# The join between two stages of a vision tower reordered, and a weight scaling moved from VectorE to ScalarE

## The edit

Five things are changed, all in the attention phase. The scaling of the weight tile in the odd steps is done by ScalarE in place of VectorE. `sizes` measures a tile in every even step from step 4 on, in place of one in every step from step 18. The weight loads have two alternating semaphores in place of four, and a load waits for the one two before it. The joined stretch has another order of calls on TensorE, ScalarE and VectorE. The semaphores of the joined stretch are taken from the set of the attention steps, so that there is one set, cleared once, in place of two.

```diff
+class Part:
+    def __init__(self, sems, prefix):
+        self.sems, self.prefix = sems, prefix
+    def __getitem__(self, name):
+        return self.sems[self.prefix + name]
...
-            s, cl = Sems(nc, sub, "at"), Sems(nc, sub, "am")
+            s = Sems(nc, sub, "at")
+            cl = Part(s, "class_")
...
+                        if t > 1:
+                            sp.wait_ge(s[f"ffn{t % 2}"], landed(t - 2))
...
                     def integers(b, turn, k):
                         if k == 1:
+                            act.wait_ge(s["winv"], turn + 1)
+                            act.activation(raw, raw, ACT.Identity, bias=magic[:], scale=winv[:]).then_inc(s["qbig"], 1)
                             act.wait_ge(s["qbig"], turn + 1)
...
                     def sizes(b, turn, k):
-                        if b >= KT + 6:
-                            t = b - KT - 6
...
-                            size(t)
+                        if k == 0 and turn < SLOTS - 2:
+                            size(turn)
...
 VectorE, quantum:
+                            after(dve, s["qbig"], turn)
                             dve.reciprocal(winv[:], wsc[:]).then_inc(s["winv"], 1)
-                        else:
-                            dve.wait_ge(s["winv"], turn + 1)
-                            ts(raw, raw, winv[:], MAGIC, ALU.mult, ALU.add).then_inc(s["qbig"], 1)
...
 TensorE, joined stretch:
-                    class_values(0, 10)
-                    at(mean_x, B - 3)
+                    class_values(0, 6)
                     at(out_bias, B - 1)
                     at(out_a, B - 1)
                     at(out_b, B - 1)
+                    class_values(6, 12)
+                    at(mean_x, B - 3)
                     pe.wait_ge(cl["vec"], 1)
                     pe.matmul(class1[:, 0:4], onesr, vec, start=True, stop=True).then_inc(cl["spread"], 1)
-                    class_values(10, 18)
+                    class_values(12, 20)
                     at(mean_x, B - 2)
-                    class_values(18, B)
+                    class_values(20, B)
...
-                    org(4)
                     pe.wait_ge(cl["meanT"], 1)
...
                     last.then_inc(cl["qr"], 1)
-                    org(5)
+                    org(4)
+                    pe.wait_ge(cl["qrs"], 1)
+                    pe.matmul(m8[:B, 64:64 + EXPERTS], qr, w["keys"], start=True, stop=True).then_inc(cl["sr"], 1)
                     pe.wait_ge(cl["xlcTl"], 1)
                     base(0, 1)
-                    pe.wait_ge(cl["qrs"], 1)
-                    pe.matmul(m8[:B, 64:64 + EXPERTS], qr, w["keys"], start=True, stop=True).then_inc(cl["sr"], 1)
-                    base(1, 2)
-                    org(6)
-                    base(2, 4)
-                    org(7)
-                    base(4, 6)
+                    org(5)
                     pe.wait_ge(cl["er"], 1)
...
-                    base(6, 7)
+                    base(1, 2)
...
                     last.then_inc(cl["coeft"], 1)
-                    base(7, KT)
+                    base(2, 3)
+                    org(6)
+                    base(3, 4)
+                    org(7)
+                    base(4, KT)
...
 VectorE, joined stretch:
-                    at(stats_1, B - 2)
                     class_scale()
                     at(low_1, B - 3)
+                    at(stats_1, B - 2)
                     at(residual, B - 1)
```

More of the change, by code:

```diff
@@ L692, in attend_phase, with landed @@
             vnew, means = small[:, 256:256 + P + 2 * HEADS], qkv[:, 2, 0:KT]
+            def landed(t):
+                return 16 * sum(2 if KT <= i < KT + RT else 1 for i in range(t % 2, t + 1, 2))
             HB = T // HEADS
@@ L749, in ffn_in @@
                         t = b // 2
+                        if t > 1:
+                            sp.wait_ge(s[f"ffn{t % 2}"], landed(t - 2))
                         if t < KT:
-                            sp.dma_start(w["raw_org"][:, t, :], dram["org"][t * P:(t + 1) * P, :]).then_inc(s["org"], 16)
+                            sp.dma_start(w["raw_org"][:, t, :], dram["org"][t * P:(t + 1) * P, :]).then_inc(s[f"ffn{t % 2}"], 16)
                         elif t < KT + RT:
@@ L755, in ffn_in @@
                                              dram["down"][:, kt * P:(kt + 1) * P, :].rearrange("e p r -> p e r"))\
-                                  .then_inc(s["down"], 16)
+                                  .then_inc(s[f"ffn{t % 2}"], 16)
                         else:
@@ L762, in ffn_in @@
                                          dram["up"].rearrange("e r o -> (e r) o")[j * P:(j + 1) * P, :])\
-                              .then_inc(s["up" if j < 2 else "up2"], 16)
+                              .then_inc(s[f"ffn{t % 2}"], 16)
                     def bias_rows(b, turn, k):
@@ L841, in _ @@
                     sp.wait_ge(s["bo"], 16)
[L842 to L845, removed]
+                    sp.wait_ge(s["ffn0"], landed(SLOTS - 2))
+                    sp.wait_ge(s["ffn1"], landed(SLOTS - 1))
                     sp.wait_ge(cl["cls"], 16)
@@ L931, in mean_x @@
                         after(pe, s["mean"], b)
-                        if b == B - 3:
-                            pe.wait_ge(cl["pc"], 1)
                         for kt in range(KT):
@@ L987, in org @@
                         if kt == 0:
-                            pe.wait_ge(s["org"], 16 * KT)
+                            pe.wait_ge(s["ffn0"], landed(KT - 2))
+                            pe.wait_ge(s["ffn1"], landed(KT - 1))
                             pe.wait_ge(s["pT"], B)
@@ L1154, in size @@
                     def size(t):
+                        act.wait_ge(s[f"ffn{t % 2}"], landed(t))
                         after(act, s["size"], t)
@@ L1158, in sizes @@
                     def sizes(b, turn, k):
-                        if b >= KT + 6:
-                            t = b - KT - 6
-                            for first, name, count in ((0, "org", KT), (KT, "down", KT), (KT + RT, "up", 2)):
-                                if t == first:
-                                    act.wait_ge(s[name], 16 * count)
-                            size(t)
+                        if k == 0 and turn < SLOTS - 2:
+                            size(turn)
                     act.activation(wpair[:, 0], w["wqkv"][:, 0:2], ACT.Copy, scale=wscale[:, 0:1]).then_inc(s["whi"], 1)
@@ L1189, in _ @@
                     last.then_inc(cl["ze"], 1)
-                    act.wait_ge(s["up2"], 32)
                     size(SLOTS - 2)
@@ L1209, in _ @@
                     org(2)
-                    rest(3)
                     org(3)
@@ L1214, in _ @@
                     act.activation(carried["xlcTh"][:], xlct, ACT.Copy, scale=X_SCALE).then_inc(cl["xlcTh"], 1)
+                    rest(3)
                     org(4)
-                    rest(4)
-                    org(5)
-                    rest(5)
                     act.wait_ge(cl["nr"], 1)
                     act.activation(er, sr, ACT.Exp, bias=nr, scale=128.0 ** -0.5, accum_out=esum).then_inc(cl["ee"], 1)
+                    org(5)
+                    rest(4)
                     org(6)
+                    rest(5)
                     org(7)
@@ L1548, in _ @@
                     rest(2)
-                    org(2)
                     dve.wait_ge(cl["xlcT"], 1)
@@ L1555, in _ @@
                        .then_inc(cl["xlcTl"], 1)
-                    rest(3)
-                    org(3)
-                    org(4)
+                    org(2)
                     dve.wait_ge(cl["qr"], 1)
                     dve.tensor_copy(qr, m8[:, 32:64]).then_inc(cl["qrs"], 1)
-                    rest(4)
-                    org(5)
+                    org(3)
                     dve.wait_ge(cl["sr"], 1)
@@ L1570, in _ @@
                     dve.tensor_scalar(er, er, einv, None, ALU.mult).then_inc(cl["er"], 1)
-                    org(6)
-                    org(7)
+                    org(4)
                     dve.wait_ge(cl["ct"], 1)
                     dve.tensor_copy(ccT, m8[:EXPERTS, 96:96 + B]).then_inc(cl["cT"], 1)
-                    rest(6)
+                    org(5)
                     dve.wait_ge(cl["coeft"], 1)
@@ L1578, in _ @@
                                       U_SCALE / X_SCALE, None, ALU.mult)
+                    rest(4)
+                    org(6)
+                    rest(5)
+                    org(7)
+                    rest(6)
                     rest(7)
```

## What the kernel has to compute

```python
h = h + _L0_attn_ref(_layernorm(h, axis=-1), L0_attn_Wqk_w, ...)   # 8 heads of 16, softmax
h = h + _L0_ffn_ref(_layernorm(h, axis=-1), L0_ffn_W_org, L0_ffn_lora_down, L0_ffn_lora_up, ...)
h = h + _L1_attn_ref(_layernorm(h, axis=-1), L1_attn_eta)
h = h + _L1_ffn_ref(_layernorm(h, axis=-1), ..., w1, b1, w3, b3)
...
def _fake_quant_lastdim(x):          # of the weights w1 and w3, row by row
    s = jnp.max(jnp.abs(x), axis=-1, keepdims=True) / QMAX
    s = jnp.maximum(s, 1e-08)
    q = jnp.clip(jnp.round(x / s), -QMAX, QMAX) * s
    return q
...
base = jnp.einsum('bsi,oi->bso', x, W_org)
q = jnp.einsum('bi,ki->bk', x.mean(axis=1), Wq)
coeffs = jax.nn.softmax(jnp.einsum('bk,ek->be', q, lora_keys) / math.sqrt(K), axis=-1)
h = jnp.einsum('bsi,eir->bser', x, lora_down)
delta = jnp.einsum('be,bser,ero->bso', coeffs, h, lora_up)
```

## Where the time went without the edit

| | before |
|---|---|
| time, median of 3 runs | 1787.42 us (1785.7 to 1787.79) |
| profiled execution | 1784.11 us, span 1782.4 us |
| TensorE (PE) busy | 1651.1 us, 93% |
| VectorE (DVE) busy | 1435.5 us, 81% |
| ScalarE (ACT) busy | 815.0 us, 46% |
| 360 to 450 us, attention steps: PE, DVE, ACT busy | 87.91, 86.08, 75.43 of 90 us |
| 450 to 540 us, attention steps with `sizes`: PE, DVE, ACT busy | 86.83, 84.41, 81.04 of 90 us |
| 600 to 620, 620 to 640, 640 to 660 us, joined stretch: PE busy, granted clock | 17.10 us, 0.59; 19.29 us, 0.50; 16.10 us, 0.72 |

### Profiler output for the unedited kernel

The page is one execution under the profiler, slowest core; times in us unless marked ns, Lnnn a source line. Parts: engine busy times, 40 slices in busy tenths (PEclk is TensorE's granted clock), DMA queues, the critical chain, the costliest instruction groups (busy, mean ns, idle before and its releaser), DMA issues.

```text
span 1782.4 us, 35761 instructions
## 1 busy us (share of the span) xinstructions
PE 1651.1 (93%) x13931; PEld 1084.2 (61%) x13931; DVE 1435.5 (81%) x3037; ACT 815.0 (46%) x1338; POOL 171.7 (10%) x416
## 2 busy tenths in 40 slices
PE   2488889999999998999999999999999999999986
PEld 1377778888887765555565565555655655556532
DVE  7999779999999773778788787887887878878776
ACT  5699658888988540223323233232232332323321
POOL 1000022222222100000000000000000000000000
PEclk7689979999999769999999999999999999999989
DMA  1163658999988464324324234243242342423311
GB/s 50 36 179 95 140 151 231 246 244 243 256 239 216 143 154 110 74 60 88 92 66 106 65 73 103 59 94 82 65 107 64 79 98 62 109 66 67 89 36 39
DMA packets 349052, 203.83 MB, mean 114 GB/s; under 512 B 299360, under 2 KB 321136, under 8 KB 348944
## 3 DMA queue, kind: packets, MB, share of 16 engines
q1 hardware_dynamic: 348640, 202.25, 46.7%
q10 hardware_dynamic: 304, 0.13, 0.1%
HBM read 59.39 MB, written 71.64 MB: 74 GB/s over the span
## 4 chain that ended last, share of the span: by engine, by line
PE 57%; DVE 3%; issue 0%; DMA 0%; ACT 0%; POOL 0%; DVEq 0%; SPq 0%
PE tw_y L1762 6%; PE tw_y L1761 6%; PE tw_y L1760 6%; PE tw_h L1771 6%; PE tw_h L1839 6%; PE tw_ubank L1748 3%; PE tw_ubank L1750 3%; PE tw_ubank L1749 3%; PE tw_y L1827 3%; PE tw_y L1829 3%; PE tw_y L1828 3%; PE tw_r L1807 1%; PE tw_r L1803 1%; PE tw_r L1805 1%; PE tw_gram L1780 1%; PE tw_r L1804 1%
## 5 line engine op out<-in xcount | busy, mean ns | idle before, releaser
L1963 ACT ACTIVATE tw_q<-tw_yb 128x1024 bf16<-128x1024 f32 x32 | 33.8, 1058 | 430.5 <-DVE tw_yb L1658 430.5
L1990 POOL TENSOR_TENSOR tw_s<-tw_v,tw_mhalf 128x1 f32<-128x1 f32 x32 | 48.6, 1519 | 753.5 <-DVE tw_v L1669 753.5
L1839 PE MATMUL tw_h<-w_quant,tw_q2T 128*128 128x512 bf16 x512 | 118.5, 385 | 0.4 <-DMA tw_q2T<-tw_q 0.4
L1771 PE MATMUL tw_h<-w_quant,tw_qT 128*128 128x512 bf16 x512 | 115.7, 379 | 1.5 <-DVE tw_ob L2048 0.9
L1935 ACT ACTIVATE tw_hb<-tw_hb 128x1024 f32<-128x1024 f32 x32 | 33.8, 1057 | 156.8 <-DVE tw_hb L2082 156.8
L270 PE MATMUL tok_out<-w_ffn,tok_g 128*128 128x256 f32 x192 | 66.5, 432 | 37.4 <-DVE w_ffn L418 20.8
L2126 DVE TENSOR_SCALAR tw_sums<-tw_rrs 1x1 f32 (+1 forms) x32 | 4.5, 142 | 117.9 <-PE tw_ubank L1809 117.9
L1827 PE MATMUL tw_y<-w_ffn,tw_uTh 128*128 128x512 f16 x256 | 97.3, 380 | 0.0
L1760 PE MATMUL tw_y<-w_ffn 128*128 128x512 f16 x256 | 97.0, 379 | 0.0
L1761 PE MATMUL tw_y<-w_ffn 128*128 128x512 f16 x256 | 97.0, 379 | 0.0
L1762 PE MATMUL tw_y<-w_ffn 128*128 128x512 f16 x256 | 97.0, 379 | 0.0
(11 more groups left out here) (588 smaller groups left out, 4920.3 us busy)
## 6 DMA issues: line engine op xcount, KB each, us to landing
x_scratch<-tok_st SPq DMA_DIRECT2D x64, 256.0 KB, 4.3
x_scratch<-w_quant SPq DMA_DIRECT2D x32, 512.0 KB, 3.4
xp_scratch<-w_quant SPq DMA_DIRECT2D x32, 512.0 KB, 5.3
tw_x<-x_scratch SPq DMA_DIRECT2D x32, 512.0 KB, 4.6
out<-tw_ob SPq DMA_DIRECT2D x32, 512.0 KB, 5.1
w_quant<-x_scratch SPq DMA_DIRECT2D x19, 512.0 KB, 4.6
w_ffn<-in_L_ffn_w SPq DMA_DIRECT2D x32, 256.0 KB, 4.0
w_ffn<-x_scratch SPq DMA_DIRECT2D x8, 512.0 KB, 4.5
```

Of the source, the lines that this page charges most:

```text
L1771: last = pe.matmul(h[:, cols], qT[:, kt, :], w["w1"][:, kt, cols], start=(kt == 0), stop=(kt == KT - 1))
L1839: last = pe.matmul(h[:, cols], q2T[:, kt, :], w["w3"][:, kt, cols], start=(kt == 0), stop=(kt == KT - 1))
```

## On the chip

The edit hardly moved the run time (+0.33%).

The changed kernel takes 1791.15 us (median of 15 runs, 1788.02 to 1794.84) against 1786.04 us before (15 runs, 1780.32 to 1790.47): ratio 1.0033, 95% interval 1.0022 to 1.0044. It is slower by about 5 us, and the time lies above the forecast range.

What follows compares the result with a forecast made beforehand. TensorE and VectorE were taken to alternate at the end of attention steps, so relieving VectorE gains little. +2.0 (attention) - 1.2 (join) - 2.5 (boundary) = -1.7 us gives 1785.7 us, range 1780.5 to 1789.0.

Steps and rivals of the forecast that it cites:

- the join: Joined stretch after the attention: earlier output product shrinks VectorE's 4.32 us wait, TensorE's 2.19 us wait stays; -1.2 us.
- the boundary: Behind the attention: one semaphore set saves a clearing and a barrier; 2.5 us taken of a 4.1 us difference.
- VectorE gains about nothing in the odd step: Odd attention steps: the 0.70 us of scaling taken from VectorE only lengthens its 0.17 us wait for TensorE's values.
- The nine early odd steps become like the late ones: Early odd attention steps: ScalarE's added scaling makes VectorE wait for its delayed split, 9 x 0.22 = +2.0 us.
- The late odd steps stay, since measuring moves out and scaling moves in: Late odd attention steps: ScalarE swaps measuring a weight tile for scaling, so these steps stay as they are.
- The strongest way to slower: Early odd steps: ScalarE's activation delays the exponentials, 9 x 0.75 = 6.8 us, boundary gives little: about 1793 us; slower 0.15.

## Review

### Why the prediction was wrong

The forecast was 1785.7 us, 1.7 us less than the 1787.42 us known then, made of +2.0 us in the attention, -1.2 us in the join (the stretch in which the last batches and the class row run interleaved) and -2.5 us at the boundary behind it. The measured time is 1791.15 us against 1786.04 us. The sizes of the parts come from one traced execution of each kernel, and these two differ by 10.7 us, twice the 5.1 us between the medians.

- **The main cause of the loss is TensorE's clock, which falls to 1.2 GHz in 9 of 14 pairs of attention steps because the added activation on ScalarE makes TensorE wait.** In the traces the attention takes 353.5 us with the change against 336.5 us before. With TensorE's waits filled by useless matmuls it takes 339.5 us at a full clock of 1.00, 14.0 us less, though the added matmuls cost 1.1 us in their first step (11.83 against 10.76 us). The kernel before paid about 2.5 us for two falls of its own. So of the 17.0 us about 12 are the clock and about 5 the delay itself (estimates from these numbers). With the scaling back on VectorE and everything else of the change in, the attention takes 332.5 us at 1.00 and the kernel 1770.3 us, 21 us less than the changed one.
- **"VectorE gains about nothing in the odd step": right.** It waits for the values from TensorE there; its wait of 0.17 us became 0.82 us, and the step stayed at 11.02 us.
- **"The nine early odd steps become like the late ones (from step 18 on, where ScalarE measured a weight tile as well), at 0.22 us each, +2.0 us": the chain was right, and this is the term that failed, by what it left out: +17.0 us in the traces.** ScalarE reaches the exponentials late, the high part that it makes next comes 0.27 us late to VectorE, and TensorE waits 0.33 us at the output bias. The stretch behind a typical early odd step grows by 0.36 us (11.28 to 11.64), and that behind the first by 1.2 us (to 12.49). But the price was read as a delay of VectorE alone, with nothing for TensorE's clock. In the late steps of the kernel before, where ScalarE was loaded the same way, the clock had already fallen twice (12.83 and 12.81 us for a step that otherwise took 11.6), and the windows from 450 to 580 us showed 0.97. After the change every pair has that load, 9 steps in the trace fall, and a fall costs 1.27 us in a typical step (12.91 against 11.64) and 4.5 us in the longest (16.14 us).
- **"The late odd steps stay, since measuring moves out and scaling moves in": right about ScalarE's load (10.8 us in such a step before, 10.7 us after), wrong about the time.** The stretches behind them were the slow ones, and five of these went from 60.4 to 63.5 us, with four falls in place of two. Moving the measuring to the even steps without moving the scaling in takes the attention to 332.5 us, 4.0 us under before: the change had that gain in hand and gave it away with the scaling.
- **The join: right in sign and near in size.** From the start of the stretch to the last instruction of VectorE it went from 70.1 to 68.2 us, -1.9 against -1.2 forecast. VectorE's wait for the output product shrank from 4.32 to 1.79 us, and TensorE's wait for the class row stayed (2.19 to 2.18 us). That the order of the calls brought the 1.9 us is not shown: with the same order and the scaling put back the stretch took 64.4 us, and the granted clock there was 0.71 against 0.68.
- **The boundary: right, mis-sized.** VectorE's idle time fell from 5.2 to 3.5 us, 1.7 of the forecast 2.5.
- **The strongest way to slower** named the right engine, and its 1793 us was nearer than the forecast, but that is luck: it was made of a delay of 0.75 us in each of nine steps, where the typical step measured 0.36 us, and the clock, which it did not have, made most of the loss.

The Trainium skill ("TensorE: Matmul & The Clock Gate", section "A second HAM failure mode: psum-queue depth-cycling") describes a kernel whose TensorE idles for short moments between groups of matmuls so often that it swings between the two clocks, and whose throughput falls though the median matmul is as fast as at full clock. The traces here agree in part: behind waits of 0.26 and 0.33 us the clock falls to 0.50 and the step takes 12.91 us, but in another step with the same waits it stays at 1.00 and the step takes 11.64 us.

What stays open: which of the steps with such waits fall. With the attention part of the change alone, old join, 13 of the 14 even steps fell and the kernel took 1801.6 us, 10.5 us more than the changed one, while the traces give the join only 3.6 us. And it was not tried to leave VectorE relieved while ScalarE does the scaling elsewhere, so the harm is shown for this place in ScalarE's order, not for ScalarE as such.

### What to carry to other kernels

Before work is moved to an engine with a low busy share, look at the step in which it lands and at what that engine does next there: here ScalarE was busy 9.8 of 11.0 us in the odd step, and its next job was on the chain to TensorE. Where TensorE is busy nearly all the time, price a new wait on it with the clock as well, and take granted clocks just under 1.00 in similar steps of the old trace as the warning; here a fall cost 1.27 us behind a wait of 0.33 us. A kernel that is slower by 0.3% can hold a gain of 0.8% (1770.3 us against 1786 us with the scaling put back): the parts of a joint change are worth running apart.

### What the runs showed of the hardware that was not expected

TensorE's clock fell to half for about 3 us in steps where it waited at most 0.5 us at a time (0.84 us in one): in 9 of 14 pairs of steps of the changed kernel, and in 13 of 14 with the attention part alone, eleven pairs in a row. Such waits did not always bring a fall; other steps with the same waits kept the full clock. But with the waits filled by useless matmuls, which raised TensorE's busy time in a pair's first step from 11.03 to 11.59 us, no step fell, and the kernel with the added work was 10.9 us faster.
